# A first table filled during setup and the first stage's first eight units, and wide tables filled from the ninth unit on

## The edit

- T1's 196 fills are divided: 12 in setup's first block, 72 behind the weight loads in its second, and 112 on ScalarE in the first stage, 14 behind the copy of each of its first eight units. Setup no longer waits for them. GpSimd waits for all 196 ahead of the first scatter.
- The first stage has eight slots (four before) for gathered rows, rows to scatter and indices. Its scatters come eight units behind the gathers (four before).
- T23 and T45 are both filled on ScalarE's queue (T45 was on SyncE's), four fills for each edge unit from the ninth on. The last 32 fills go into the second stage, two for each of its first 16 units, and the wait for all of them stands at its end.

```diff
-            for pool, pairs in ((dma_pool, dmas), (row_dma_pool, row_dmas), (pool_dma_pool, pool_dmas)):
+            for pool, pairs, slots in ((dma_pool, dmas, NS), (row_dma_pool, row_dmas, ES), (pool_dma_pool, pool_dmas, pool_slots)):
                 for k, (name, by) in enumerate(pairs):
-                    q[name] = Steps(pool[k][0], pool[k][1], by)
-                    slots = len(pool[k][0])
-                    pool[k][1] = [before + by * in_slot(units, slots, slot) for slot, before in enumerate(pool[k][1])]
+                    q[name] = Steps(pool[k][0][0:slots], list(pool[k][1][0:slots]), by)
+                    for slot in range(slots):
+                        pool[k][1][slot] += by * in_slot(units, slots, slot)
...
-        s_zero = sem("s_zero")
+        s_zero, s_fill = sem("s_zero"), sem("s_fill")
+        SORT_FILLS, MORE_FILLS = 12, 14
+        FIRST_FILLS = N_UNITS - NS * MORE_FILLS
...
-                    with act.Fori(0, N_UNITS // 2) as i:
-                        act.dma_start(unit_rows(T1, i * UNIT), fill1[:, :, :].rearrange("p j f -> p (j f)")).then_inc(s_zero, 16)
+                    with act.Fori(0, SORT_FILLS) as i:
+                        act.dma_start(unit_rows(T1, i * UNIT), fill1[:, :, :].rearrange("p j f -> p (j f)")).then_inc(s_fill, 16)
...
-                    sp.wait_ge(s_zero, 16 * N_UNITS)
...
 
-                    with act.Fori(N_UNITS // 2, N_UNITS) as i:
-                        act.dma_start(unit_rows(T1, i * UNIT), fill1[:, :, :].rearrange("p j f -> p (j f)")).then_inc(s_zero, 16)
+                    with act.Fori(SORT_FILLS, FIRST_FILLS) as i:
+                        act.dma_start(unit_rows(T1, i * UNIT), fill1[:, :, :].rearrange("p j f -> p (j f)")).then_inc(s_fill, 16)
...
 
-            q = take(E_UNITS, ["idx", "tr", "cp", "scan", "post", "sidx", "rows"], [], [("keep", 16), ("saved", 16)], [("gath", 64), ("scat", 64)])
+            q = take(E_UNITS, ["idx", "tr", "cp", "scan", "post", "sidx", "rows"], [], [("keep", 16), ("saved", 16)], [("gath", 64), ("scat", 64)], NS)
+            LATE = 8
...
-                raw, xT, agg, mask, out_rows = (several("raw", 4, (G, D)), several("xt", 4), several("agg", 4), several("mask", 4),
-                                                several("rows", 4, (G, T1W)))
+                raw, xT, agg, mask, out_rows = (several("raw", 8, (G, D)), several("xt", 4), several("agg", 4), several("mask", 4),
+                                                several("rows", 8, (G, T1W)))
+                take_from, put_to = several("from", 8, (G,), I32), several("to", 8, (G,), I32)
                 block = sub.enter_context(nc.Block())
 
                 @block.gpsimd
                 def _(pool):
-                    gather_and_scatter(pool, q, raw, out_rows, x_table, to_table, ["tr"], 4)
+                    limit = pool.to_reg(bound)
+
+                    def body(t):
+                        for s in range(NS):
+                            t.value(q["idx"], s)
+                            t.value(q["tr"], s - NS)
+                            t.value(q["sidx"], s - LATE)
+                            t.value(q["rows"], s - LATE)
+                        for s in range(NS):
+                            if t.valid(s):
+                                pool.wait_ge(s_tp, 4)
+                                t.passed(q["idx"], s)
+                                t.passed(q["tr"], s - NS)
+                                for j in range(G):
+                                    nc.gpsimd.indirect_dma_start(
+                                        raw[:, s, j, :], None, x_table[:, :],
+                                        bass.IndirectOffsetOnAxis(ap=take_from[:, s, j:j + 1], axis=0)).then_inc(q["gath"][s], 16)
+                            u = s - LATE
+                            if t.valid(u):
+                                if isinstance(t.i, int) and t.i * NS + u == 0:
+                                    pool.wait_ge(s_fill, 16 * N_UNITS)
+                                pool.wait_ge(s_tp, 4)
+                                t.passed(q["sidx"], u)
+                                t.passed(q["rows"], u)
+                                for j in range(G):
+                                    nc.gpsimd.indirect_dma_start(
+                                        to_table[:, :], bass.IndirectOffsetOnAxis(ap=put_to[:, u % NS, j:j + 1], axis=0),
+                                        out_rows[:, u % NS, j, :], None,
+                                        bounds_check=limit, oob_is_err=False).then_inc(q["scat"][u], 16)
+
+                    turns(pool, NS, E_UNITS, body, lag=LATE)
+                    for s in range(NS):
+                        pool.wait_ge(q["scat"][s], q["scat"].base[s] + 64 * in_slot(E_UNITS, NS, s))
 
...
@@ -773,19 +808,16 @@
                             if not t.valid(s):
                                 continue
                             t.passed(q["scan"], s - 4)
-                            sp.dma_start(mask[:, s, :], keep_row[bass.ds(t.row(s, UNIT), UNIT)].partition_broadcast(P)).then_inc(q["keep"][s], 16)
-                            for k in range(2):
-                                sp.dma_start(unit_rows(T45, t.i * (NS * UNIT) + (2 * s + k) * UNIT), fill45[:, :]).then_inc(s_zero, 16)
-
-                    turns(sp, ES, E_UNITS, body, lag=4)
-                    sp.wait_ge(s_zero, 16 * (3 * N_UNITS + 4 * G))
+                            sp.dma_start(mask[:, s % 4, :], keep_row[bass.ds(t.row(s, UNIT), UNIT)].partition_broadcast(P)).then_inc(q["keep"][s], 16)
+
+                    turns(sp, NS, E_UNITS, body, lag=4)
...
-                        for s in range(ES):
+                        for s in range(NS):
                             if t.valid(s):
                                 t.passed(q["tr"], s)
                                 t.passed(q["scan"], s - 4)
                                 t.passed(q["saved"], s - 4)
-                                nc.scalar.copy(xT[:, s, :], ps[s % 2][:, :]).then_inc(q["cp"][s], 1)
-                                for k in range(2):
-                                    act.dma_start(unit_rows(T23, t.i * (NS * UNIT) + (2 * s + k) * UNIT), fill23[:, :]).then_inc(s_zero, 16)
-
-                    turns(act, ES, E_UNITS, body)
+                                nc.scalar.copy(xT[:, s % 4, :], ps[s % 2][:, :]).then_inc(q["cp"][s], 1)
+                                if isinstance(t.i, int) and t.i == 0:
+                                    with act.Fori(FIRST_FILLS + s * MORE_FILLS, FIRST_FILLS + (s + 1) * MORE_FILLS) as i:
+                                        act.dma_start(unit_rows(T1, i * UNIT), fill1[:, :, :].rearrange("p j f -> p (j f)")).then_inc(s_fill, 16)
+                                else:
+                                    for table, fill in ((T23, fill23), (T45, fill45)):
+                                        for k in range(2):
+                                            act.dma_start(unit_rows(table, (t.i - 1) * (2 * NS * UNIT) + (2 * s + k) * UNIT), fill[:, :]).then_inc(s_zero, 16)
+
+                    turns(act, NS, E_UNITS, body)
...
-                        for s in range(ES):
+                        for s in range(NS):
                             if t.valid(s):
-                                gather_index(t, q, s, gather_idx)
+                                t.passed(q["gath"], s - NS)
+                                nc.vector.tensor_copy(take_from[:, s, :], gather_idx[:, bass.ds(t.row(s, G), G)]).then_inc(q["idx"][s], 1)
...
-                                scatter_index(t, q, u)
+                                t.passed(q["scat"], u - NS)
+                                nc.vector.tensor_copy(put_to[:, u % NS, :], scatter_idx[:, bass.ds(t.row(u, G), G)]).then_inc(q["sidx"][u], 1)
                             u = s - 3
...
@@ -888,6 +927,7 @@
                                 sp.dma_start(unit_rows(R2, t.row(u, UNIT)), out_rows[:, u % 4, :]).then_inc(q["srow"][u], 16)
 
                     turns(sp, NS, E_UNITS, body, lag=9)
+                    sp.wait_ge(s_zero, 16 * (2 * N_UNITS + 4 * G))
...
                                 t.passed(q["acc"], u - 4)
                                 t.passed(q["scan"], u - 4)
                                 nc.scalar.activation(hid_t[:, u % 4, :], ps[u % 2][:, :], ACT.Relu, bias=col["L0_b1"][:, 0:1]).then_inc(q["hid"][u], 1)
+                            if isinstance(t.i, int) and t.i < 2:
+                                for table, fill in ((T23, fill23), (T45, fill45)):
+                                    act.dma_start(unit_rows(table, (2 * (E_UNITS - NS) + NS * t.i + h) * UNIT), fill[:, :]).then_inc(s_zero, 16)
 
                     turns(act, NS, E_UNITS, body, lag=5)
 
@@ -2285,7 +2328,7 @@
 
         with early:
             hop_first_phase(x_in, T1)
-        edges_l0_phase()
+            edges_l0_phase()
         hop_l0_phase(x_in, hid)
         edges_l1_phase()
```

(14 more changed lines are left out.)

## The program it belongs to

```python
def _sage_conv(x, edge_index, W_l, W_r, b):          # layer 0, twice
    src, dst = (edge_index[0], edge_index[1])
    msg = jnp.take(x, src, axis=0)
    summed = jax.ops.segment_sum(msg, dst, num_segments=n)
    cnt = jax.ops.segment_sum(jnp.ones((src.shape[0],), x.dtype), dst, num_segments=n)
    agg = summed / jnp.maximum(cnt, 1.0)[:, None]
    return agg @ W_l + x @ W_r + b
...
edge_index = jnp.stack([src, dst])
x = _layernorm(x + _L0_gnn_ref(x, edge_index, ...), axis=-1)   # two mean aggregations
x = _layernorm(x + _L1_gnn_ref(x, src, dst, ...), axis=-1)     # one mean aggregation
x = _layernorm(x + _L2_gnn_ref(x, src, dst, ...), axis=-1)     # a max and a mean aggregation
x = _layernorm(x + _L3_gnn_ref(x, edge_index, edge_type_8, ...), axis=-1)   # attention over edges
```

## Where the time went without the edit

| What | us |
|---|---|
| time, median of 3 runs | 8074.65 |
| the profiled execution's own time | 8087.15 |
| its span in the trace | 8085.5 |
| GpSimd busy in the span | 5651.2 (70%) |
| TensorE busy in the span | 5730.4 (71%) |
| the ordering flag is written (first block of setup) | at 13.06 |
| second block of setup: first instruction | at 74.39 |
| last vector work of setup starts (two copies, 0.68) | at 144.89 |
| first instruction of the first stage | at 180.92 |
| second stage: first instruction | at 1244.89 |

### Profiler output for the unedited kernel

One profiled execution on the slowest core, in us unless ns is written; L12 is line 12 of the kernel. 1 busy time (PEld: TensorE's weight loads), 2 busy tenths in 40 slices (PEclk: granted clock), 3 DMA queues, 4 the chain that ended last, 5 costly groups with the idle time before them and its releaser, 6 DMA issues. The chain is left out here.

```text
span 8085.5 us, 145599 instructions
## 1 busy us (share of the span) xinstructions
PE 5730.4 (71%) x31574; PEld 4031.4 (50%) x31574; DVE 5132.6 (63%) x14004; ACT 4325.1 (53%) x10294; POOL 5651.2 (70%) x4924
## 2 busy tenths in 40 slices
PE   0222226778777768877777787888867777799998
PEld 0222225556666546655555565666633333455554
DVE  1212223444444447777777776777777787799999
ACT  0000001225444446678888897888843333377777
POOL 0777777777777777656666654444457777799999
PEclk9855558999989989999999999999989999899999
DMA  9888875679999968888888888888832333344443
GB/s 312 316 283 290 292 273 175 206 218 340 326 328 338 326 221 293 284 272 261 271 268 276 274 266 292 308 307 309 307 100 85 93 95 93 99 148 146 146 147 121
DMA packets 1312683, 1921.79 MB, mean 238 GB/s; under 512 B 170061, under 2 KB 633905, under 8 KB 1312400
## 3 DMA queue, kind: packets, MB, share of 16 engines
q1 hardware_dynamic: 1100230, 1472.67, 54.3%
q0 software_dynamic: 150528, 289.36, 12.2%
q10 hardware_dynamic: 61690, 157.43, 5.3%
HBM read 1036.71 MB, written 929.98 MB: 243 GB/s over the span
## 5 line engine op out<-in xcount | busy, mean ns | idle before, releaser
L682 POOL DMA_INDIRECT T<-hop_rows,idx_s x784 | 882.8, 1126 | 420.6 <-issue 214.7
L673 POOL DMA_INDIRECT hop_raw<-R,idx_g x784 | 816.0, 1041 | 423.1 <-issue 353.9
L1656 POOL DMA_INDIRECT layer_raw<-R,idx_g x392 | 447.7, 1142 | 547.0 <-issue 537.4
L793 PE MATMUL ps<-ident,first_raw 128*128 128x128 f32 x392 | 109.1, 433 | 811.0 <-DMA first_raw<-in_x_dram,idx_g 811.0
L673 POOL DMA_INDIRECT first_raw<-in_x_dram,idx_g x392 | 419.0, 1069 | 229.6 <-issue 123.8
L814 ACT COPY first_xt<-ps 128x512 f32<-128x512 f32 x98 | 57.4, 586 | 975.2 <-PE ps L793 975.2
L2140 POOL TENSOR_TENSOR inv_root<-f_var,minus_half 128x12 f32<-128x12 f32 x204 | 478.2, 2344 | 57.0 <-DVE f_var L2281 57.0
L1894 POOL DMA_INDIRECT T<-att_rows,idx_s x392 | 432.5, 1103 | 121.8 <-issue 117.9
L841 DVE COPY first_rows<-row_place 128x16 f32 (+1 forms) x98 | 18.2, 186 | 785.3 <-PE ps L800 785.3
L1885 POOL DMA_INDIRECT s_h<-xa,idx_t x392 | 389.3, 993 | 178.7 <-issue 126.8
L649 POOL DMA_INDIRECT edges_raw<-R,idx_g x392 | 418.1, 1067 | 128.4 <-issue 106.4
(11 more groups left out here) (302 smaller groups left out, 20218.9 us busy)
## 6 DMA issues: line engine op xcount, KB each, us to landing
T<-fill SPq DMA_DIRECT2D x196, 512.0 KB
T<-fill ACTq DMA_DIRECT2D x196, 512.0 KB
hop_na<-T SPq DMA_DIRECT2D x392, 256.0 KB
layer_nag<-T SPq DMA_DIRECT2D x196, 512.0 KB
T<-fill ACTq DMA_DIRECT2D x196, 264.0 KB
hop_nag<-T SPq DMA_DIRECT2D x196, 264.0 KB
f_ag<-T SPq DMA_DIRECT2D x196, 264.0 KB
R<-edges_rows SPq DMA_DIRECT2D x196, 256.0 KB, 4.3
```

Of the source, the lines that this page charges most:

```text
L673: nc.gpsimd.indirect_dma_start(raw[:, s, j, :], None, from_table[:, :], bass.IndirectOffsetOnAxis(ap=idx_g[:, s, j:j + 1], axis=0)).then_i ...
L682: nc.gpsimd.indirect_dma_start(to_table[:, :], bass.IndirectOffsetOnAxis(ap=idx_s[:, u % 4, j:j + 1], axis=0), rows_out[:, u % 4, j, :], None,
L1656: nc.gpsimd.indirect_dma_start(raw[:, s, j, :], None, R5[:, :], bass.IndirectOffsetOnAxis(ap=idx_g[:, s, j:j + 1], axis=0)).then_inc(q["ga ...
```

## On the chip

Faster: a run takes 1.2% less time than it did.

The changed kernel takes 7976.3 us, the median of 4 runs (7971.99 to 7980.55), against 8070.93 us before, measured beside it in 4 runs: a ratio of 0.9883, 95% interval 0.9866 to 0.9901. That is about 95 us less where 20 were forecast, and outside the forecast's range. The profiled execution took 7972.41 us, its span is 7970.8 us.

What follows compares the result with a forecast made beforehand. The prediction took GpSimd to set the first stage's pace, with scatters waiting for all 196 fills. It summed 28 us gained there and 8 us charged in the second stage to net 20 us: 8054 us, range 8034 to 8073.

Steps and rivals of the forecast that it cites:

- the silent one: Stages after the second: the forecast's sum has no term for them, so no gain or loss there.
- Gathers start near 90 us: Setup's end: second block's vector chain ends near 88 us, so gathers start near 90, some 92 us earlier.
- The sorting block: Setup's first block: with the ordering flag written at 13.06 us, it should end near 17 us.
- the second block's fills: Setup's second block: its fills start 20.4 us after the sorting block's end near 17, at 38 us.
- The last fill lands at 202 us, with nine units gathered: First stage: 184 fills remaining at 38 us end at 172 to 202, taken as 202; 36 gather calls done.
- The forecast's way to the other side: First and second stages: last fill at 220 us, second stalls about 20; 10 gained, 20 lost, 8085 us; slower 0.06.
- The first stage gives 28 us: First stage: ends at 1209 us against 1237, 28 us gained, with 1.345 us per indirect DMA.
- 8 us given back in the second stage: Second stage's first 16 units: 32 fills of 512 KB add traffic, mostly absorbed; 8 us charged.
- The net of 20 us: Whole kernel: 28 us gained in the first stage, 8 us charged in the second, net 20 us.

## Review

### Why the prediction was right about the part it looked at and wrong about the time

**The main cause of the measured outcome is where VectorE's code came to stand.** The loop of the fifth stage has 309 VectorE instructions. In the kernel before, VectorE waited some 2 us at the loop's top in every pass, behind the jump back, and 3.2 us more at a place 11 instructions below. The change wrote 109 more VectorE instructions ahead of the loop, and so moved the second wait to 30 instructions below the top, where it cost 1 us. A pass went from 57.2 to 53.6 us and the stage from 1409 to 1343 us; 45 of these 67 us are that wait, most of the rest are shorter waits of VectorE for TensorE and ScalarE. With those 109 instructions put into a branch that is never taken, and nothing else changed, the kernel before took 8003.2 us against 8080.8 (ratio 0.9906), of a total change of 0.9883. With 60 instead, the stage had 22 packets on the DMA queue that brings instructions, where there had been 121, and none in the passes of the loop; both waits were gone, a pass took 51.0 us, and the kernel 7956.2 us. With the changed kernel's VectorE code moved back to where it stood, modulo 128 instructions, it took 8054.4 us (0.997), and the fifth stage 1405.8.

**The step that failed** is the silent one: that stages whose source the change leaves alone keep their time. The forecast added up the first stage's earlier end (28 us) and a charge in the second (8 us), and put every other stage at nothing without saying why. In the changed kernel's profile the fifth stage, whose source is the same, took 67 us less. The profile before had the sign: in the fifth stage VectorE waits 43 us for "issue" at the loop's first line and 43 us at a line just below, for nothing that the profile shows (23 us more at that second line are put down to ScalarE).

**The Trainium skill** has the mechanism, on the page "Runtime: NRT & Kernel Launch", section "Instruction fetch mechanics": an engine other than TensorE holds 512 instructions of its stream, and a taken branch to a target outside what is held stalls it for a fetch. This case agrees in kind: where VectorE's loop was fetched again, each pass waited for some 2 us at its top; where it was not, it didn't. The page's blocks are of 16 KiB, 256 instructions. Here the wait recurs at the same 11 instructions when the loop has moved by 128 (109 + 19), and the packets that go with it are of 8192 bytes, so for VectorE the step is 128, and the measurement decides. Packets of the page's size occur as well, on a second instruction queue (q8): 50 or 51 of 16384 bytes, as many in the kernel without these waits as in those with them. And a loop shorter than 512 instructions did not always stay: 309 of them over four blocks of 128 were fetched again.

**Gathers start near 90 us: right.** They started at 89.93. The sorting block ended at 15 us (17 forecast), and the second block's fills began at 35.5 (38).

**The last fill lands at 202 us, with nine units gathered: right.** The first scatter ran at 203.54 us, behind 36 gathers. The forecast had already allowed for the idle transfer time behind the first 12 fills, since it began with 184 fills still to do at 38 us. The forecast's way to the other side, a last fill at 220 us and 20 us lost in the second stage, did not come about in either half.

**The first stage gives 28 us: about right.** Its last DMA ended at 1201.8 us, 35 earlier, and the second stage began 32.3 us earlier. The surplus is in the pace: GpSimd's 748 remaining indirect DMAs from 203.54 to 1201.77 us are 1.335 us each, and the forecast took 1.345 from the stage before the change. With all the fills of the first table put back into setup, the stage ended 27 us later again.

**8 us given back in the second stage: wrong, nothing measurable.** With its 32 wide fills the second stage took 540.8 us in the changed kernel; without them, but with VectorE's code at the same place, 540.0. Two more profiles agree: 538.5 without the fills (code moved by 60), 536.8 with them (first table filled in setup). The fills fitted in beside the gathers.

**The net of 20 us for what the change does on purpose: right, in part by luck.** With VectorE's code placement taken out the changed kernel was 24 us faster (15 to 34). Its terms were not so near: the profile shows 32 us gained where 28 were forecast and none lost where 8 were, which gives 32, and other stages differ by 4 to 9 us either way from one profile to the next. The forecast's range reached down to 8034 us, and the outcome, 7976, left it through the cause that was not in the sum.

**Open.** The second stage took 548.6 us in the profile before, 540.0 with only VectorE's code moved by 109, and 543.3 in the changed kernel with that code moved back, which lies between. The fourth took 588.7 before and 577.7 to 580.9 in each of the other five kernels, the one with VectorE placed as before among them. Those 8 and 9 us are from one profile each; whether they are the placement of some engine's code, or how one execution differs from another, was not tried.

### What to carry to other kernels

An edit that adds or removes instructions moves all later code of that engine, and a long loop far away may gain or lose several us a pass, as here (57.2, 53.6 or 51.0 us for the same work). Before crediting a change, compare the time of each stage, also of those it doesn't touch, and if one of them moved, shift its code by a few dozen instructions in a branch that is never taken. When one pass written out is faster than the same pass in a loop (51.0 against 57.2 us here), look at the engine whose waits at the loop's top are put down to "issue". Fill work that must precede scatters can overlap with everything that only reads: here the first stage ended 27 us later when the first table's fills went back ahead of the gathers, and the kernel of 8 ms lost some 18.

### What the hardware showed that I had not expected

- A loop of 309 VectorE instructions was fetched again on every pass when it lay over four blocks of 128 instructions (11 or 30 in the first), and not when over three (79 in the first): 120 or 121 instruction packets of 8192 bytes in the stage against 22. The wait behind the jump was 2.1 to 2.4 us on average in the first case (2.0 with the changed kernel's code moved by 19) and none in the second.
- The second wait was shorter with more distance: 3.2 us when the next block began 11 instructions below the top, about 1 us at 30.
- TensorE's granted clock was higher where these pauses were shorter. 900 us of the fifth stage (3600 to 4500 us in the changed kernel, 3700 to 4600 in the other two) show a mean of 0.94 before, 0.97 after, and 1.00 with no refetch. The clock records show stretches at 1.2 GHz between those at 2.4: 15 before, mostly of 6.8 us, in some 16 passes; 13 after, all but one of 3.4 us, in some 17 passes; none with no refetch. Windows of the kernel before, the changed one, and the one moved by 60:

```profile
3700.00:4600.00 900.00, 708.71 (x4293) 532.99 (x4294) 711.85 (x2334) 792.18 (x2070) 558.75 (x503) 0.94 0.84 270
```

```profile
3600.00:4500.00 900.00, 744.98 (x4587) 556.91 (x4587) 762.34 (x2497) 848.48 (x2224) 603.44 (x540) 0.97 0.90 289
```

```profile
3700.00:4600.00 900.00, 761.66 (x4801) 568.31 (x4800) 789.21 (x2614) 886.20 (x2334) 622.56 (x566) 1.00 0.94 304
```

- One DMA queue carried all the fills: in the changed kernel ScalarE's queue issued every fill of the three tables (260.20 MB against 157.43 before), and the first stage ran at the same pace (1.335 us an indirect DMA, 1.345 before).
